# The two attentions of a third layer: from two lanes of tiles to two streams through all tiles

**Trace summary.** How to read it: one execution, slowest core, us unless ns; L and a number is a source line. 1 busy time by engine, 2 the same in 40 slices (tenths; PEclk the granted TensorE clock), 3 DMA queues, 4 the chain that set the end, 5 groups by cost and what they waited for, 6 DMA issues and landing times. The chain is left out here.

```text
span 2440.3 us, 25078 instructions
## 1 busy us (share of the span) xinstructions
PE 1795.4 (74%) x9382; PEld 1340.3 (55%) x9382; DVE 890.7 (36%) x3085; ACT 636.7 (26%) x1435; POOL 143.6 (6%) x150
## 2 busy tenths in 40 slices
PE   4979797982898299238797979846999377763994
PEld 3757566672676155126575757545888255542773
DVE  5454535235000455864343433330110344452111
ACT  1424242330221135142324242322222022220210
POOL 0000000003000314000000000001000200002002
PEclk9989898785899599557888898977999655555997
DMA  4010101005342310001000000014554200002442
GB/s 189 1 43 1 43 1 43 1 1 229 126 143 83 87 29 1 0 0 39 1 20 1 20 1 1 1 39 166 181 181 160 61 17 18 18 9 87 139 138 84
DMA packets 58891, 146.61 MB, mean 60 GB/s; under 512 B 16182, under 2 KB 40787, under 8 KB 50195
## 3 DMA queue, kind: packets, MB, share of 16 engines
q1 hardware_dynamic: 54162, 132.43, 16.0%
q0 software_dynamic: 4608, 12.59, 1.6%
HBM read 124.09 MB, written 20.89 MB: 59 GB/s over the span
## 5 line engine op out<-in xcount | busy, mean ns | idle before, releaser
L344 PE MATMUL PS<-work 128*128 128x256 f32 (+7 forms) x3904 | 683.1, 332 | 24.3 <-PEq L269 10.9
L344 PEld LDWEIGHTS PS<-work 128*128 128x128 f32 (+2 forms) x3904 | 555.7, 180 | 163.9 <-issue 48.1
L344 PE MATMUL PS<-params,work 128*128 128x256 f32 (+2 forms) x1056 | 265.5, 405 | 20.3 <-DVE X L1421 19.6
L344 PEld LDWEIGHTS PS<-params,work 128*128 128x128 f32 x1056 | 189.4, 202 | 94.7 <-issue 71.5
L1179 ACT ACTIVATE work<-PS,work 128x256 f32<-128x256 f32 (+2 forms) x248 | 121.6, 490 | 375.6 <-PE PS L344 375.6
L432 DVE TENSOR_TENSOR work<-PS,work 128x512 f32<-128x512 f32 x128 | 88.4, 690 | 236.5 <-PE PS L391 236.3
L391 PE MATMUL PS<-work 64*128 64x256 f32 (+1 forms) x512 | 158.3, 444 | 2.2 <-DVE work L578 2.2
L344 PE MATMUL PS<-work,params 128*128 128x128 f32 (+4 forms) x480 | 136.7, 452 | 26.7 <-DMA work<-ctxT 21.0
L950 POOL DMA_INDIRECT slots_in<-XN_all,work x48 | 50.3, 1048 | 1528.7 <-DVE work L1071 1515.0
L464 ACT ACTIVATE work<-work,maxes 128x256 f32<-128x256 f32 x256 | 118.6, 504 | 57.4 <-DVE maxes L440 57.4
L1197 DVE TENSOR_TENSOR work<-PS,work 128x256 f32<-128x256 f32 (+2 forms) x78 | 33.0, 423 | 255.0 <-PE PS L344 255.0
(11 more groups left out here) (333 smaller groups left out, 1962.1 us busy)
## 6 DMA issues: line engine op xcount, KB each, us to landing
work<-l2f_experts SPq DMA_DIRECT2D x28, 1024.0 KB, 5.3
work<-l0f_experts SPq DMA_DIRECT2D x14, 1024.0 KB, 5.3
work<-l3f_experts SPq DMA_DIRECT2D x14, 1024.0 KB, 5.2
slots_out<-work SPq DMA_DIRECT2D x68, 128.0 KB
work<-ctxT SPq DMA_DIRECT2D x16, 512.0 KB
work<-slots_in SPq DMA_DIRECT2D x62, 128.0 KB, 2.1
params<-params_a SPq DMA_DIRECT2D x1, 5696.0 KB, 22.0
params<-params_e SPq DMA_DIRECT2D x1, 4354.0 KB, 30.2
```

The costliest lines, as they stand in the source:

```text
L344: last = nc.tensor.matmul(out_, lhsT(i), rhs(i), start=(first and i == 0), stop=(last_ and i == n - 1))
```

**Timings so far.**

- median of three runs: 2442.19 us (2428.31 to 2457.57)
- the profiled execution: 2442.78 us, its span 2440.3 us
- mean granted clock of PE: 0.818 of full speed
- PE busy, of the span: 1795.4 us, 74%
- PEld busy: 1340.3 us, 55%
- DVE, ACT, POOL busy: 890.7 us, 636.7 us, 143.6 us

**Task.**

```python
x = x + _L2_xattn_ref(_layernorm(x), ctx_1024, ctx_1024, mask, Wq, bq, Wk, bk, Wv, bv, Wo, bo)
x = x + _L2_attn_ref(_layernorm(x), k, v)

def _L2_xattn_ref(...):            # 16 heads of 16 columns
    q, k, v = heads(query @ Wq.T + bq), heads(key @ Wk.T + bk), heads(value @ Wv.T + bv)
    scores = einsum('bhqd,bhkd->bhqk', q, k) / sqrt(16)
    scores = where(mask, -1e9, scores)
    return merge(softmax(scores) @ v) @ Wo.T + bo

def _L2_attn_ref(q, k, v):         # a bank of 2048 keys and values, shared by all tokens
    scores = einsum('btd,nd->btn', q, k)
    gated = gelu(scores / norm(scores, axis=-1, keepdims=True) * sqrt(2048))
    return einsum('btn,no->bto', gated, v)
```

**Patch.** The block of memsets and the four lane programs go. Five new programs (`e2_load`, `e2_pool`, `e2_vector`, `e2_scalar`, `e2_tensor`) run both attentions for all tiles, first the cross-attention of all eight, then the bank attention of all eight. A unit of the cross-attention is now one head pair of both batches (still eight a tile, 64 in all). Its scores are matmuls over the 32 rows of that head pair alone; `scores(u)` issues two units at once, alternating between the row groups of the two pairs and between two of four score banks. The mixing alternates between the batches. Keys and values of the next tile, and the projection of the last, are side jobs at given units, through one bank, `SIDE_E`; `Free` (moved out of `b2_tensor`, not changed) holds who must read that bank before it is written again. POOL makes the value buffers' ones, the key masks and the spread queries. The masks of all tiles come in one DMA, and norms, transposes and queries are made for four tiles at a time. The diff, cut to its core (waits that guard buffers in twos are partly left out):

```diff
-    for L in LANES:
-        ...
+    UNITS_E = TILES * PAIRS
+    SCORES_E, TURNS_P, MIX_E, SIDE_E = [bank(n) for n in range(4)], [bank(4), bank(5)], bank(6), bank(7)
+    def e2_load(sp):
+        sp.dma_start(RAW_B, dram["mask_b"].rearrange("(t p) k -> p t k", p=P)).then_inc(S("mask"), 16)
+        for t in range(TILES):
+            if t >= 2:
+                sp.wait_ge(S("l2x v"), 2 * (t - 1))
+            sp.dma_start(CTXT[t % 2].rearrange("p c t -> p (c t)"), stacked("ctxT", t)).then_inc(S(f"ctxT {t % 2}"), 16)
+    def e2_pool(pool):
+        for n in range(2):
+            nc.gpsimd.memset(VALUES[n], 1.0).then_inc(S("ones"), 1)
+        pool.wait_ge(S("mask"), 16)
...
+            nc.gpsimd.tensor_scalar(KEYMASK[t % 2].rearrange("p b k -> p (b k)"), RAW_B[:, t, :], -1e9, None, ALU.mult)\
+                .then_inc(S("l2x keymask"), 1)
...
+                    nc.gpsimd.tensor_tensor(
+                        QUERIES_APART[t % 2][:, at:at + 8, :],
+                        QT2[:, blk, t * P + SEQ * b:t * P + SEQ * (b + 1)].unsqueeze(1).broadcast_to([P, 8, SEQ]),
+                        K["headmask"].unsqueeze(2).broadcast_to([P, 8, SEQ]), ALU.mult).then_inc(S("l2x queries"), 1)
...
+        def keep_values(t, b):
...
+            dve.wait_ge(S("l2x v"), 2 * t + b + 1)
+            for k in range(2):
+                nc.vector.tensor_tensor(
...
+        def maximum(u):
+            t = u // PAIRS
+            if u % PAIRS == 0:
+                dve.wait_ge(S("l2x keymask"), t + 1)
+            dve.wait_ge(S("l2x scores"), u + 1)
+            if u >= 2:
+                dve.wait_ge(S("l2x probs"), 2 * (u - 1))
+            sm = SM2[u % 2].rearrange("p (b k) -> p b k", k=KEYS)
+            nc.vector.tensor_tensor(sm, SCORES_E[u % 4].rearrange("p (b k) -> p b k", k=KEYS), KEYMASK[t % 2], ALU.add)\
+                .then_inc(S("l2x masked"), 1)
+            dve.wait_ge(S("l2x masked"), u + 1)
+            c.do(nc.vector.tensor_reduce(MAXES2[u % 2], sm, AX, ALU.max))
+            nc.vector.tensor_scalar(MAXES2[u % 2], MAXES2[u % 2], -1.0, None, ALU.mult).then_inc(S("l2x max"), 1)
...
+        norm(0, "l2x")
+        keep_values(0, 0)
+        keep_values(0, 1)
+        norm(1, "l2x")
+        for u in range(UNITS_E + PAIRS):
+            t, r = u // PAIRS, u % PAIRS
+            if u < UNITS_E:
+                maximum(u)
+            if r == 1 and t:
+                divide(t - 1)
+                if t == TILES:
+                    norm(0, "l2a")
+            if r == 5 and t:
+                add(t - 1, "l2x", SIDE_E[:, 0:D], E["l2x_bo"])
+            if r == 6 and t + 1 < TILES:
+                keep_values(t + 1, 0)
+            if r == 0 and 0 < t < TILES:
+                keep_values(t, 1)
+        norm(1, "l2a")
+        for t in range(TILES):
+            dve.wait_ge(S("l2a squares"), 4 * (t + 1))
...
+                add(t - 1, "l2a", SIDE[1][:, 0:D], None)
+            for q in (1, 3):
+                dve.wait_ge(S("l2a gelu turned"), 4 * t + q + 1)
+                nc.vector.tensor_copy(GATED_T[:, 512 * q:512 * (q + 1)], TURNS_E[(4 * t + q) % 3])\
+                    .then_inc(S("l2a gT by vector"), 1)
...
+        def exps(u):
+            act.wait_ge(S("l2x max"), u + 1)
...
+            for b in range(2):
+                cut = slice(b * KEYS, (b + 1) * KEYS)
+                nc.scalar.activation(PR2[u % 2][:, cut], SM2[u % 2][:, cut], ACT.Exp, bias=MAXES2[u % 2][:, b:b + 1])\
+                    .then_inc(S("l2x probs"), 1)
+        def keep_turned(u):
+            act.wait_ge(S("l2x probs turned"), u + 1)
...
+            nc.scalar.copy(PT2[u % 2], TURNS_P[u % 2]).then_inc(S("l2x probsT"), 1)
...
+        for u in range(UNITS_E + 4):
+            t, r = u // PAIRS, u % PAIRS
+            if 1 <= u <= UNITS_E:
+                keep_turned(u - 1)
+            if u < UNITS_E:
+                exps(u)
+            if r in (1, 2) and t + 1 < TILES:
+                keep_keys(t + 1, r - 1)
+            if r == 3 and t:
+                keep_o(t - 1)
+        for g in range(GROUPS):
+            for i in range(DC):
+                keep_xnT(g, i, "l2a", TURNS_E[i])
+        for t in range(TILES):
...
+        def keys(t, i):
+            pe.wait_ge(S(f"ctxT {t % 2}"), 16 * (t // 2 + 1))
+            free.wait(0)
+            product(SIDE_E, lambda k: E["l2x_wk"][:, k, i * P:(i + 1) * P], lambda k: CTXT[t % 2][:, k, :], DC)\
...
+        def values(t, b):
+            free.wait(0)
+            for k in range(2):
+                at = (2 * b + k) * P
+                last = product(SIDE_E[:, k * D:(k + 1) * D], lambda i: CTXT[t % 2][:, i, at:at + P],
+                               lambda i: E["l2x_wv"][:, i, :], DC)
+            last.then_inc(S("l2x v"), 1)
+            free.until(0, S("l2x vs"), 4 * t + 2 * b + 2)
...
+        def scores(u):
+            t, p = u // PAIRS, u % PAIRS
+            if p % 4 == 0:
+                pe.wait_ge(S("l2x queries"), 4 * t + 2 * (p // 4) + 2)
+                pe.wait_ge(S("l2x ks"), DC * t + p // 4 + 1)
+            if u >= 4:
+                pe.wait_ge(S("l2x masked"), u - 2)
+            for b in range(2):
+                for n in range(2):
+                    at, rows = 8 * (2 * (p // 4) + b) + 2 * ((p + n) % 4), slice(32 * ((p + n) % 4), 32 * ((p + n) % 4) + 32)
+                    last = nc.tensor.matmul(SCORES_E[(u + n) % 4][:, b * KEYS:(b + 1) * KEYS],
+                                            QUERIES_APART[t % 2][rows, at:at + 2, :].rearrange("p h t -> p (h t)"),
+                                            KT2[t % 2][rows, p // 4, b * KEYS:(b + 1) * KEYS], start=True, stop=True)
+            last.then_inc(S("l2x scores"), 2)
+        def turn(u):
+            pe.wait_ge(S("l2x probs"), 2 * u + 2)
+            if u >= 2:
+                pe.wait_ge(S("l2x probsT"), u - 1)
+            for i in range(4):
+                last = nc.tensor.transpose(TURNS_P[u % 2][:, i * P:(i + 1) * P], PR2[u % 2][:, i * P:(i + 1) * P], ident)
+            last.then_inc(S("l2x probs turned"), 1)
+        def mix(u):
+            t, p = u // PAIRS, u % PAIRS
+            pe.wait_ge(S("l2x probsT"), u + 1)
+            if p == 0:
+                pe.wait_ge(S("l2x vs"), 4 * t + 4)
+                if t:
+                    pe.wait_ge(S("l2x o"), t)
+            for s in range(2):
+                for k in range(2):
+                    for b in range(2):
+                        at = (2 * b + k) * P + SEQ * s
+                        last = nc.tensor.matmul(MIX_E[SEQ * b:SEQ * (b + 1), head17(p, s)], PT2[u % 2][:, at:at + SEQ],
+                                                VALUES[t % 2][:, 2 * b + k, head17(p, s)], start=(k == 0), stop=(k == 1))
+            last.then_inc(S("l2x mixed"), 1)
...
+        scores(0)
+        for u in range(UNITS_E + 5):
+            t, r = u // PAIRS, u % PAIRS
+            if u < UNITS_E:
+                turn(u)
+            if u % 2 == 0 and u + 2 < UNITS_E:
+                scores(u + 2)
+            if 1 <= u <= UNITS_E:
+                mix(u - 1)
+            if t + 1 < TILES and r in (0, 1):
+                keys(t + 1, r)
+            if t and r == 2:
+                turn_o(t - 1)
+            if t and r == 3:
+                project(t - 1)
+            if t + 1 < TILES and r in (5, 7):
+                values(t + 1, r // 7)
...
+        turn_normed(0, "l2a", TURNS_E)
+        pe.wait_ge(S("l2a xnT"), DC)
+        bank_scores(0)
+        turn_normed(1, "l2a", TURNS_E)
+        pe.wait_ge(S("l2a xnT"), 2 * DC)
+        free.wait(0)
+        for t in range(TILES):
+            turn_gated(t)
+            if t + 1 < TILES:
+                bank_scores(t + 1)
+            bank_mix(t)
...
-    def e_load(L, sp):
-        ...
-    def e_vector(L, dve, c):
-        ...
-    def e_scalar(L, act):
-        ...
-    def e_tensor(L, pe):
-        ...
-    lanes_block(e_load, e_vector, e_scalar, e_tensor)
```

More of the change, by code:

```diff
@@ L1387, in b2_pool, with __init__, wait, until @@
             nc.gpsimd.tensor_tensor(X[:, t, :], X[:, t, :], B["l1f_b2"], ALU.add).then_inc(S("l1f biased"), 1)
+    class Free:
+        def __init__(self, pe):
+            self.pe, self.reader = pe, [None, None]
+        def wait(self, n):
+            if self.reader[n]:
+                self.pe.wait_ge(*self.reader[n])
+        def until(self, n, sem, count):
+            self.reader[n] = sem, count
     class Stream:
@@ L1692, in b2_tensor @@
     def b2_tensor(pe):
[L1693 to L1706, removed]
+        free = Free(pe)
         def scores_of_l1x(u):
@@ new lines, in build @@
+    CTXT, KT2 = ([work(DC, 512), work(DC, 512)] for _ in range(2))
+    GATED, GATED_T = (REGION[:, n * 2048:(n + 1) * 2048] for n in range(2))
+    VALUES = [work(4, HEADS * DV), work(4, HEADS * DV)]
+    QT2 = work(DC, TOKENS)
+    KEYMASK = [work(2, KEYS), work(2, KEYS)]
+    RAW_B = work(TILES * 2 * KEYS // 4).bitcast(dram["mask_b"].dtype).rearrange("p (t k) -> p t k", k=2 * KEYS)
```

(42 more changed lines are left out.)

249 lines of the change are left out of this document (165 added, 84 removed).

**Estimate beforehand.** PE was taken to bound the layer, in part at 1.2 GHz. Start 39 + clock 6 + loop 174 + bank stream 145 = 364 us instead of 517, 153 less: 2442.8 - 153 = 2290 us, range 2266 to 2342.

**Effect.** The edit saved 4.7% of the run time.

The changed kernel takes 2334.88 us (median of 4 runs, 2310.79 to 2343.53) where the kernel before, on the same chip, takes 2447.15 (4 runs): a ratio of 0.953, 95% interval 0.944 to 0.963. The forecast was 2290, with a range of 2266 to 2342. The direction and the range held; of the 153 us that I expected from the layer, 39 are missing.

A forecast was written before the change was run, and what follows sets the result against it.

The forecast's parts named there:

- The start: From the previous layer's end to the loop's first turn: masks, contexts, first keys, values and queries; 39 us.
- The loop's prices: PE work in the 64-unit loop: scores 0.91 us a pair, mixing 0.54 and turn 0.53 a unit.
- the rival in which they don't: Loop scores: row groups run one after another, 20 us more in all, 2310 us; chance 0.15.
- more switches of shape: Loop: three tile shapes instead of two, 64 added switches costing 6 to 13 us, 2297 to 2303; chance 0.07 alone.
- The wait at place 7: Loop, once a tile: DVE waits for values with unit 7's maximum queued behind, delaying PE's turn; 1.5 us a tile.
- step 3: Clock at the loop's start: half clock after PE's idle costs 6 us (2.1 to 10), full clock in the loop later.
- step 2: Loop of 64 units: 22.4 us a tile, 17 for the last without keys and values; 174 us.
- the milder form of my rival: Loop: a third of it at half clock costs 48 us, 2338 us; clock partly down, chance 0.13.
- the clock stays down: Loop and bank stream: half clock doubles both, 2553 us and slower; chance 0.02 for most of it down.
- The bank stream: Bank attention after the loop: 42 us through the first tile, six tiles 93, the last 10; 145 us.
- the key mask: On POOL in the loop: between 0.35 us and four times 1.04, under POOL's 22 us, so it adds zero.

The follow-up runs named there:

- experiment 1: Changed kernel with DVE keeping the next tile's first two value blocks one unit later, behind the maximum queued after them; 2296.76 us, ratio 0.943; again 2290.93 us.
- experiment 5: Kernel of experiment 1 with both units of a pair contracting the same 32 rows, one row group instead of two; one run, 2363.36 us.
- experiment 2: Changed kernel with eight unread identity transposes filling PE's wait ahead of the turn at place 7 of each tile; 2289.17 us, ratio 0.946.
- experiment 3: Changed kernel with scores contracting all 128 rows again instead of 32; 2303.96 us, ratio 0.947.
- the last kernel: Changed kernel with values kept later, full-row scores in the first tile, unread products in the last, ACT's second-group copies after the bank's first squares; 2273.82 us, ratio 0.933.

**Why the prediction was right, and where it was not.**

The start, 39 us forecast and 44.2 measured. The mask ahead of the context cost what I took: the first product came 8.2 us into the stage, where I had 8.6. Keys and values with their four evacuations took 15.0 us instead of 12.2, 1.7 of it because all eight key passes ran at half clock (3.78 and 3.75 us a product), not four; the two groups, up to the first scores, 17.1 instead of 14.6, with half clock again at 1136 (3.38 us for four passes); scores to turn 3.9 instead of 3.65.

**The loop's prices** were small misses. The pair's scores cost 1.07, not 0.91, the mixing 0.57, not 0.54: 0.16 x 4 + 0.03 x 8 = 0.9 us a tile. My 22.4 us a tile had 20.9 of work in it, and experiment 1 measured 21.8. Row groups overlap (experiment 5: 1.91 us with one of them, 1.07 with two), so the rival in which they don't is out, and more switches of shape can explain no more than these 0.9, 7 us in all.

**The wait at place 7** was there, with the cause that I gave, once in each of seven tiles, 1.33 us for 1.5.

**The step that failed is step 3,** in its sentence "Later there is no idle over 1.5 us" and in the 1.00 that followed from it. I charged the wait with its own length and let the clock recover after the first 20 us, on the strength of the second layer's stream, which has column halves but contracts all 128 rows. In experiment 2 the same lateness, all but 0.31 us of it filled with work, gives 23.2 us a tile; the changed kernel's tiles 2 to 7 average 25.6. So the clock costs 2.4 us a tile there, 14 in six tiles, beside 0.9 for prices. The first tile took 32.7 us where I had 28.4, the last 26.5 where I had 17: it has the fewest jobs, so PE waits in it for DVE and ACT, and 34 us at half clock begin there. Not all of these 9.5 us are the clock's: in experiment 3 the last tile ran at 1.00 but for its last 3 us and still took 21.6, with four waits of 0.56 to 1.48 us. So the 17 of step 2 left out waits too; no run says how the 9.5 divide. Added up: 4.3 + 6 x 3.2 + 9.5 = 33 us, the whole miss of the loop.

So what happened is the milder form of my rival "the clock stays down", a third of the loop at half clock, 2338 us, to which I gave 0.13. That its total lies so near the measured time is partly luck: it charges 48 us, where the loop missed by 33, the clock's and all else together; 5 us of the start and the 8 that came in ahead of the stage make up the rest. I had weighed this rival on PE being busy or not. The runs show that what the array works on counts as well: with 32-row scores the clock fell behind waits that it mostly outlasted with full rows. With all rows, the loop has 21 us more of PE work at full clock ((1.83 - 1.07 - 0.10) x 32) and took 16 us less time.

**The bank stream,** 145 forecast and 146: 42.3 us to the end of the first tile's mixing for my 42, tiles 15.56 us apart for 15.5. POOL was busy 46 us in the layer (40 forecast), the key mask 1.50 us, within its bounds, and nothing waited for it.

The forecast's own loop can be had, with other edits than I had in mind: the last kernel's 175.3 us stand beside my 174 + 6.

**What to carry to other kernels.**

Price a wait on PE not by its length alone: see what the granted clock does behind it, and how much of the array the work around it uses. Look in every engine's order for an instruction that waits for PE and has PE's next input queued behind it, and move it one place back (one line here, 27 us in the loop). Where a wait can't go, work that nobody reads, or full rows instead of narrow ones, can be the faster kernel.

**What the runs showed of the hardware that I had not expected.**

- The granted clock fell to 0.50 while PE had no idle time at all, when its scores used one group of 32 rows at a time: 17.1 us at 0.50 with PE busy 17.10, and 0.87 over 160 us with PE busy 160.00. With two groups at a time, 131 us at 1.00.
- A wait of about 1.3 us was followed by half clock in seven of seven tiles with 32-row scores (three profiles), in four of seven with 128-row scores, and one of 0.67 us with 128 rows in none. In the first tile even waits of 2.7 and 0.9 us were followed by none with 128-row scores (four profiles), and by 6 to 10 us of half clock with 32-row scores (six profiles).
- Two row groups overlap also where the program has four passes of the one and then four of the other (1.07 us either way), and column halves partly when eight and eight (0.83 us, against 0.57 alternating).
- Where scores and turn have the same tile shape, the turn costs 0.43 us instead of 0.53.
